# Mixture-of-experts rows sorted in two halves, the first scattered earlier, and tail rows of the shared expert paired

**Profile.** How to read it: one execution, slowest core, us unless ns; L and a number is a source line. 1 busy time by engine, 2 the same in 40 slices (tenths; PEclk the granted TensorE clock), 3 DMA queues, 4 the chain that set the end, 5 groups by cost and what they waited for, 6 DMA issues and landing times.

```text
span 422.6 us, 9797 instructions
## 1 busy us (share of the span) xinstructions
PE 383.8 (91%) x3833; PEld 233.5 (55%) x3834; DVE 235.4 (56%) x543; ACT 143.8 (34%) x296; POOL 145.5 (34%) x252
## 2 busy tenths in 40 slices
PE   3989899998999899999999999995899999999795
PEld 3445465665557566545734644642566666666353
DVE  3169465796879669621671652241255556556457
ACT  3476506552834432161043311011333333432010
POOL 8404101600430061020000056665356676766400
PEclk9999869999999999999999999999799999999789
DMA  8930200000000000089970012222533343321198
GB/s 269 290 127 5 101 3 2 2 5 2 2 2 5 3 0 5 2 266 299 273 185 2 0 52 93 90 86 93 150 94 109 91 113 111 95 77 38 35 324 272
DMA packets 32573, 39.83 MB, mean 94 GB/s; under 512 B 4231, under 2 KB 29202, under 8 KB 32532
## 3 DMA queue, kind: packets, MB, share of 16 engines
q1 hardware_dynamic: 29124, 30.74, 25.2%
q0 software_dynamic: 3408, 8.51, 5.7%
HBM read 23.24 MB, written 16.91 MB: 95 GB/s over the span
## 4 chain that ended last, share of the span: by engine, by line
PE 64%; DVE 12%; POOL 7%; issue 6%; ACT 5%; DMA 4%; SPq 0%; DVEq 0%; ACTq 0%; POOLq 0%
PE at_ps L1714 12%; PE work L1365 8%; POOL xs_sorted L596 7%; PE work L1398 5%; PE work L1379 4%; PE work L1735 4%; PE at_ps L1434 3%; PE work L1526 3%; PE work L1737 3%; DMA xs_sorted<-h2tok,pos_u 3%; PE at_ps L1398 2%; PE at_ps L1698 2%; PE work L1576 2%; PE o_even L1489 2%; PE at_ps L1576 1%
## 5 line engine op out<-in xcount | busy, mean ns | idle before, releaser
L596 POOL DMA_INDIRECT xs_sorted<-h2tok,pos_u x32 | 32.4, 1011 | 70.9 <-DVE pos_u L959 56.6
L1714 PE MATMUL at_ps<-arena 128*128 x156 | 55.8, 481 | 0.2 <-ACT arena L851 0.2
L625 POOL DMA_INDIRECT ys_tokens<-er_pos,goal_u x39 | 40.6, 1041 | 30.0 <-DVE er_pos L1289 23.6
L1031 DVE TENSOR_TENSOR hs<-work,hs 128x512 f32<-128x512 f32 (+1 forms) x24 | 16.6, 691 | 56.5 <-PE work L1365 45.5
L1379 PE MATMUL work<-sdn_sb,hs 128*128 128x256 f32 x192 | 47.6, 393 | 0.0
L645 ACT ACTIVATE hs<-work 128x512 f32<-128x512 f32 (+1 forms) x24 | 14.3, 596 | 93.9 <-PE work L1365 81.3
L555 POOL TENSOR_TENSOR sq<-sq,sg 128x512 f32<-128x512 f32 x8 | 10.0, 1275 | 103.3 <-issue 103.3
L1379 PEld LDWEIGHTS work<-sdn_sb,hs 128*128 128x128 f32 x192 | 34.0, 189 | 13.7 <-issue 10.4
L1365 PE MATMUL work<-h2T,sup_sb 128*128 128x512 f32 x80 | 36.1, 598 | 1.1 <-DVE hs L1031 0.7
L1714 PEld LDWEIGHTS at_ps<-arena 128*128 128x128 f32 x156 | 27.0, 193 | 15.1 <-issue 7.1
L855 ACT ACTIVATE arena<-at_ps 128x176 f32<-128x176 f32 x39 | 12.4, 318 | 58.9 <-PE at_ps L1714 58.9
(11 more groups left out here) (243 smaller groups left out, 742.6 us busy)
## 6 DMA issues: line engine op xcount, KB each, us to landing
xs_sorted<-state SPq DMA_DIRECT2D x10, 526.0 KB, 11.7
h2tok<-xs_sorted SPq DMA_DIRECT2D x20, 263.0 KB, 2.8
arena<-ys_tokens SPq DMA_DIRECT2D x8, 512.0 KB, 7.4
arena<-in_e_up SPq DMA_DIRECT2D x8, 352.0 KB, 5.9
x_sb<-in_x SPq DMA_DIRECT2D x4, 512.0 KB, 6.8
out_rows<-x_sb SPq DMA_DIRECT2D x16, 128.0 KB, 4.1
sup_sb<-in_s_up SPq DMA_DIRECT2D x2, 640.0 KB, 5.1
hs<-in_wmod SPq DMA_DIRECT2D x1, 1024.0 KB, 7.6
```

What stands on the lines that cost most here:

```text
L596: g.indirect_dma_start(out=xs_dram, out_offset=bass.IndirectOffsetOnAxis(ap=pos_u[:, k, t:t + 1], axis=0), in_=h2tok[:, t, :], in_offset=N ...
L625: g.indirect_dma_start(out=ys_dram, out_offset=bass.IndirectOffsetOnAxis(ap=goal_u[:, i:i + 1], axis=0), in_=yout[:, q % 2, u, :], in_offs ...
L1714: ins = t_.matmul(at_ps[2 + u % 2][:, 0:2 * FE], xT[:, u % 2, k * P:(k + 1) * P], eup[:, bass.ds(e, 1), k, :].rearrange("p a n -> p (a n)" ...
```

**Starting point.**

| What | us |
|---|---|
| median of three runs | 421.0 |
| profiled execution, its time / its span | 424.38 / 422.6 |
| TensorE matmul busy (PE) | 383.8 (91%) |
| DVE, POOL, ACT busy | 235.4, 145.5, 143.8 |
| shared down projections of four blocks (line 1379, listed x192) | 47.6 |
| the 32 scatters into the sorted buffer (line 596), busy on POOL | 32.4 |
| four up matmuls of an expert tile in the loop (chain, line 1714) | 1.19 to 1.38 |
| mean granted clock of TensorE | 0.97 |

**Reference program.**

```python
h = _layernorm(x, axis=-1) * (1 + cb) + sb
xf = h.reshape(-1, c)
probs = jax.nn.softmax(xf @ gate_w.T, axis=1)
top_p, top_i = jax.lax.top_k(probs, TOPK)                  # 2 of 8 experts
combine = jnp.zeros((n, E)).at[jnp.arange(n)[:, None], top_i].set(top_p)
h1 = jnp.einsum('nc,efc->enf', xf, expert_fc1)             # 176 hidden
h2 = jnp.einsum('nc,efc->enf', xf, expert_fc2)
out_e = jnp.einsum('enf,ecf->enc', jax.nn.silu(h1) * h2, expert_proj)
y = jnp.einsum('ne,enc->nc', combine, out_e)
s1, s2 = xf @ shared_fc1.T, xf @ shared_fc2.T              # 704 hidden
shared = jax.nn.silu(s1) * s2 @ shared_proj.T
y = y + jax.nn.sigmoid(xf @ shared_gate_w.T) * shared
x = x + gb * y
```

**Patch.** Each expert gets a region of its own of 2048 + 128 rows in the sorted buffer, so a row's place needs only the counts of the tokens before it. The tokens of blocks 0 and 1 are ranked and scattered in the last slot, those of blocks 2 and 3 after the last block is routed. A table gives the first row of every tile, and SyncE loads each tile by it, eight loads of 131 KB in place of four of 263 KB. Only the 128 rows behind each expert's last row, and eight spare tiles, are zeroed. All six up parts of block 3 now lie behind the expert loop. In the shared expert's last part of 64 hidden rows, the tokens' second half is kept on partitions 64 to 127, and two down matmuls of 64 rows, one on each half of the partitions, follow each other. From the last slot on, the PSUM banks of such units take four turns in place of two.

```diff
-XS_ROWS = ESLOTS * P
+ESTRIDE = TOK + P
+SPARE = ESLOTS - TOPK * TOK // P
+XS_ROWS = NE * ESTRIDE + SPARE * P
+NTH = NTILE // 2
...
-            units.append((key, 1 - units[-1][1] % 2))
+            units.append((key, (units[-1][1] + 1) % ring[-1]))
...
+        turn(*([("SD", blk, 0), ("SD", blk, 1)] if kind == "D" else [("SA", blk, i)] + [("SB", blk, i)][:i < FTS - 1]))
...
+    turn(("RX", NBLK - 2, 0), ("RK", 0, 0))
     fill(NBLK, "second")
+    ring.append(4)
...
-EARLY_UP = 4
+                for kind, n in (("U", FTS), ("D", 1)) for i in range(n)]
+EARLY_UP = 0
...
+            for r in range(0, P, FTAIL):
+                sp.dma_start(sdn_sb[r:r + FTAIL, FTS - 1, :], s_down[(FTS - 1) * P:FS, :]).then_inc(ld_sh, 16)
...
-            for i in range(ESLOTS // 4):
-                sp.dma_start(xs_dram[i * BLK:(i + 1) * BLK, :].rearrange("(t p) c -> p t c", p=P),
+            for i in range(0, SPARE, TPB):
+                r0 = NE * ESTRIDE + i * P
+                sp.dma_start(xs_dram[r0:r0 + TPB * P, :].rearrange("(t p) c -> p t c", p=P),
                              zero_row.unsqueeze(1).broadcast_to([P, TPB, HX])).then_inc(xs_zero, 16)
+            sp.wait_ge(end_ready, 1)
+            rreg = [sp.alloc_register(f"row{u}") for u in range(EGRP)]
+            sp.load(rreg, end_u[0:1, 0:NE])
+            for r in rreg:
+                end = sp.snap(r, min_val=0, max_val=XS_ROWS - P)
+                sp.dma_start(xs_dram[bass.ds(end, P), :], zero_row).then_inc(xs_zero, 16)
+            sp.wait_ge(row_ready, 1)
+            sp.wait_ge(xs_zero, 16 * (SPARE // TPB + NE))
             sp.wait_ge(xs_ready, 16 * TOPK * NTILE)
 
-            def load_pair(q, slot):
-
-                sp.dma_start(xt[:, slot, :, :],
-                             xs_dram[bass.ds(q * (2 * P), 2 * P), :].rearrange("(t p) c -> p t c", p=P)
-                             ).then_inc(ld_xt[slot], 16)
-
-            for q in range(XPAIRS):
-                load_pair(q, q)
+            def load_tile(u):
+
+                row = sp.snap(rreg[u], min_val=0, max_val=XS_ROWS - P)
+                sp.dma_start(xt[:, u // 2, u % 2, :], xs_dram[bass.ds(row, P), :]).then_inc(ld_xt[u // 2], 16)
+
+            sp.load(rreg, row_u[0:1, 0:EGRP])
+            for u in range(EGRP):
...
+                sp.load(rreg, row_u[0:1, bass.ds(grp * EGRP + EGRP, EGRP)])
+                for u in range(EGRP):
+                    if u % 2 == 0:
+                        sp.wait_ge(xt_full, grp * EGRP + u + 2)
+                        sp.wait_ge(goal_ready, grp * EGRP + u + 2)
+                    load_tile(u)
...
-            pool.wait_ge(xs_zero, 16 * (ESLOTS // 4))
-            pool.wait_ge(posu_ready, 1)
-            pool.wait_ge(h2tok_ready, NBLK)
-            for k in range(TOPK):
-                for t in range(NTILE):
-                    sent = k * NTILE + t
+            for hf in range(2):
+                pool.wait_ge(posu_ready, hf + 1)
+                pool.wait_ge(weights_ready, hf + 1)
+                pool.wait_ge(h2tok_ready, NBLK // 2 * (hf + 1))
+                for n in range(TOPK * NTH):
+                    k, t = n // NTH, hf * NTH + n % NTH
+                    sent = hf * TOPK * NTH + n
...
+            for jj in range(2):
+                ins = a.activation(hs[jj * m:(jj + 1) * m, f, 0:BLK // 2],
+                                   bank(("SA", blk, f))[0:m, jj * (BLK // 2):(jj + 1) * (BLK // 2)], ACT.Silu)
+            ins.then_inc(silu_done, 1)
...
+            def weight_exps(hf):
+                tl = slice(hf * NTH, (hf + 1) * NTH)
+                act.wait_ge(dlog_ready, 2 * hf + 2)
+                steps.did(a.activation(dlog[hf], dlog[hf], ACT.Exp))
+                steps.did(a.activation(pw[:, tl, :], dtop[:, tl, :], ACT.Exp))
+                steps.sync()
+                a.activation(dtop[:, tl, :], dtop[:, tl, :], ACT.Copy).then_inc(pexp_ready, 1)
...
+        def pick_experts(dve, v, steps, hf):
+
+            tl = slice(hf * NTH, (hf + 1) * NTH)
+            steps.did(v.tensor_copy(topf[:, :, tl], top8i[:, tl, 0:TOPK].rearrange("p t k -> p k t")))
             steps.sync()
             for k in range(TOPK):
-                steps.did(v.tensor_tensor(onehot[:, k, :, :], iota_f[:, 0:NE].unsqueeze(1).broadcast_to([P, NTILE, NE]),
-                                          topf[:, k, :].unsqueeze(2).broadcast_to([P, NTILE, NE]), ALU.is_equal))
-            steps.sync()
-            v.tensor_tensor(picked[:, :, :], onehot[:, 0, :, :], onehot[:, 1, :, :], ALU.add).then_inc(picked_ready, 1)
-            v.tensor_tensor(dlog[:, :, :], logits[:, :, 0:NE], top8[:, :, 0:1].broadcast_to([P, NTILE, NE]),
+                steps.did(v.tensor_tensor(onehot[hf][:, k, :, :], iota_f[:, 0:NE].unsqueeze(1).broadcast_to([P, NTH, NE]),
+                                          topf[:, k, tl].unsqueeze(2).broadcast_to([P, NTH, NE]), ALU.is_equal))
+            steps.sync()
+            v.tensor_tensor(picked[hf], onehot[hf][:, 0, :, :], onehot[hf][:, 1, :, :], ALU.add).then_inc(picked_ready, 1)
...
+        def token_weights(dve, v, steps, hf):
+
+            tl = slice(hf * NTH, (hf + 1) * NTH)
+            dve.wait_ge(pexp_ready, hf + 1)
...
+        def copy_ranks(dve, v, hf, bank_):
+
+            te = bank_[:, NTH * NE:2 * NTH * NE].rearrange("p (t e) -> p e t", t=NTH)
+            v.tensor_copy(tot[hf], te).then_inc(rank_read, 1)
+            v.tensor_copy(posf[hf], bank_[:, 0:NTH * NE].rearrange("p (t e) -> p t e", t=NTH)).then_inc(rank_read, 1)
...
+        def positions(dve, v, steps, hf):
+
+            dve.wait_ge(rank_read, 2 * hf + 2)
+            tl = slice(hf * NTH, (hf + 1) * NTH)
+            steps.did(v.tensor_tensor_scan(incl[hf].rearrange("p e t -> p (e t)"),
                                            rowreset[:, :, :].rearrange("p e t -> p (e t)"),
+                                           tot[hf].rearrange("p e t -> p (e t)"), 0.0, ALU.mult, ALU.add))
+            steps.sync()
+            steps.did(v.tensor_tensor(base[hf], incl[hf], tot[hf], ALU.subtract))
+            steps.sync()
+            steps.did(v.tensor_tensor(base[hf], base[hf], ebase[:, :].unsqueeze(2).broadcast_to([P, NE, NTH]), ALU.add))
+            steps.sync()
+            steps.did(v.tensor_tensor(posf[hf], posf[hf], base[hf].rearrange("p e t -> p t e"), ALU.add))
+            steps.did(v.tensor_tensor(ebase[:, :], ebase[:, :], incl[hf][:, :, NTH - 1], ALU.add))
+            steps.sync()
+            for k in range(TOPK):
+                steps.did(v.tensor_tensor(pprod[hf], onehot[hf][:, k, :, :], posf[hf], ALU.mult))
+                steps.sync()
+                steps.did(v.tensor_reduce(pos[:, k, tl], pprod[hf], AX_X, ALU.add))
+                steps.sync()
+            v.tensor_copy(pos_u[:, :, tl], pos[:, :, tl]).then_inc(posu_ready, 1)
...
+        def tile_tables(dve, v, steps):
+
+            v.tensor_copy(end_u[:, :], ebase[:, :]).then_inc(end_ready, 1)
+            steps.did(v.scalar_tensor_tensor(out=gap[:, :], in0=iota_f[:, 0:NE], scalar=-float(ESTRIDE), in1=ebase[:, :],
...
+                    steps.did(v.tensor_copy(iota_f[:, :], iota_i[:, :]))
+                    steps.sync()
+                    steps.did(v.tensor_scalar(ebase[:, :], iota_f[:, 0:NE], float(ESTRIDE), None, ALU.mult))
+                    pick_experts(dve, v, steps, 0)
...
+                    wait_unit(dve, ("RK", 0, 0))
+                    copy_ranks(dve, v, 0, bank(("RK", 0, 0)))
...
+                    positions(dve, v, steps, 0)
+                    token_weights(dve, v, steps, 0)
...
-            routing_a(dve, v, steps)
-            routing_b(dve, v, steps)
+            pick_experts(dve, v, steps, 1)
+            token_weights(dve, v, steps, 1)
+            dve.wait_ge(rank_full, 1)
+            copy_ranks(dve, v, 1, at_ps[1])
+            positions(dve, v, steps, 1)
+            tile_tables(dve, v, steps)
...
-            for f in range(EARLY_UP, FTS):
+            for f in range(FTS):
                 mult_up(NBLK - 1, f)
-            for n in range(NTILE // 2):
-                if n == NTILE // 2 - 3:
-                    add_scaled_down(0, False)
-                combine(n)
-            steps.sync()
-            add_scaled_down(1, True)
+                for n in ((), (), (0,), (1, 2), (3, 4), (5, 6))[f]:
+                    combine(n)
+            combine(NTILE // 2 - 1)
+            steps.sync()
+            for jj in range(2):
+                add_scaled_down(jj)
...
-        def shared_down(pe, t_, begin, blk, jj):
-            pe.wait_ge(hs_ready, FTS * (blk + 1) - (1 if jj == 0 else 0))
-            if blk == NBLK - 1 and jj == 0:
-                pe.wait_ge(sdn_scaled, 2)
-            o = begin(("SD", blk, jj))
+        def shared_down(pe, t_, begin, blk, between=lambda: None):
+
+            pe.wait_ge(hs_ready, FTS * (blk + 1) - 1)
+            if blk == NBLK - 1:
+                pe.wait_ge(sdn_scaled, 1)
+            o = []
+            for jj in range(2):
```

(129 more changed lines are left out.)

76 lines of the change are left out of this document (32 added, 44 removed).

**Predicted.** The prediction took TensorE to bound the kernel, busy 383.8 of 422.6 us. Its terms, 5 + 1.3 + 4 + 1 - 1 - 1.5, summed to about 9 us gained; it forecast 411.0 us, range 405.0 to 416.0.

**After the run.** Change in run time: -3.6%.

| | before | after |
|---|---|---|
| median of ten runs each | 421.95 us | 408.44 us |
| profiled execution, its time / its span | 424.38 / 422.6 us | 409.16 / 407.4 us |
| TensorE matmul busy | 383.8 us (91%) | 374.3 us (92%) |
| granted clock, mean | 0.97 | 0.974 |

The ratio is 0.9643 with a 95% interval of 0.9593 to 0.9693, so the change makes the kernel faster by 3.1 to 4.1%. Single executions of one kernel spread over up to 7 us, and their mean granted clock with them: 0.987 in the fastest execution of the changed kernel (403.89 us), 0.971 in the slowest (410.64). The profiled execution of the kernel with grouped tails was one of the slow ones, 412.24 us, where its other three took 405.6 to 409.42.

The account below looks back on a forecast made before the run.

Parts of the forecast that it names:

- The hole nearly closes, 5 us: Ahead of the experts: TensorE's 6.4 us wait for the first expert tile's load nearly goes, some 5 us gained.
- The 1.3 us hoped for behind the hole: First four expert matmuls behind that wait: 2.71 us there, at most 1.38 later in the loop; perhaps 1.3 us gained.
- Paired tails, 4 us: Down projections of four blocks: 16 of 96 matmuls are tails, 8 us; run side by side 4, so 4 us gained.
- Four turns of banks, 1 us: PSUM banks: four turns instead of two may give 1 us.
- The up parts only move: Last block's four up parts, 13.8 us, leave the filling before the experts and return in the tail, which cancels out.
- The 1 us charged for the late additions: End of the kernel: all four last additions now follow the last matmul, costing 1 us more.
- VectorE holds up the last slot by 1.5 us: Last slot: VectorE's routing of the first half may delay it by 1 to 2 us, summed as 1.5 us lost.

**Why the prediction was right in its direction and range, and where its sum was off.**

The forecast was 411 us with a range of 405 to 416; measured were 408.44. The direction and the main mechanism held: the wait for the first expert tile went, and the up parts only changed their place. The gain was 13.5 us in the medians (15.2 between the two profiled executions) where 8.8 had been summed; 421.0 less 8.8 is 412.2, so the forecast already lay below its own sum. Several terms were badly sized, and that the tails were worth so much was luck: most of their saving came from an effect that the sum did not have.

**The main cause.** Sending the first half of the rows in the last slot takes the scatter off the path, so that TensorE's own work, no longer the load of the first tile, sets when the experts start: 271.5 us in place of 297.4. With the first 16 scatters held back and nothing else changed the kernel took 427.65 us, 19.2 more than with them early, and TensorE stood 21.0 us ahead of the experts. The earlier start is not all gain: 13.7 us of the 25.9 are up parts that moved behind the experts. What is left is TensorE's wait and TensorE's work, both shorter. Along the chain the 15.2 us are: 8.2 from the down projections (four times 2.04), some 3.3 from waits for PSUM banks between the third up part of block 0 and the end of the filling (0.5, 1.95 and 0.9 in three stretches), 2.7 from the wait ahead of the experts, 1.3 and 0.5 behind the experts, less 0.8 by which the experts' loop was longer.

The pieces depend on each other. With each 64-row tail matmul put back behind its five full ones the kernel took 414.96 us, 6.5 more; with two turns of banks 415.24 us, 6.8 more. With the new tails alone, in the kernel that still waited for its scatters, it took 421.6 against 422.82 us. What each is worth when undone adds up to more than the whole. The earlier scatter with neither the new tails nor the four turns, and with the up parts left ahead of the experts, was not measured.

**"The hole nearly closes, 5 us": half right.** The hole is TensorE's wait ahead of the experts. The forecast's own times, TensorE done near 273 us and the tiles there near 276, leave 3 us of it and a gain of 3.4, not 5; and its rows (a first scatter at 246.25, half of 48.3 us, a load of 2.76) put the tiles at 273.2. The wait fell from 6.4 to 3.7 us, 2.7 gained. The tiles were expected near 276 us and were there at 265.5: with narrower operations, the ranking matmuls between two halves of a down projection and the tile tables moved behind the positions, the second half had its positions at 236.4 us in place of 245.3 (its scatters started at 236.72, the old ones at 246.25). Some 4.3 of these 8.9 us are TensorE's: it delivered the last block's logits that much sooner (VectorE copies them at 229.12, before at 233.39). What kept the hole open was not foreseen: behind the last down projection nothing is left to do while VectorE reads it out, until 270.4 us. With that wait put behind the first transposes, these started at 267.9 and the first up matmuls at 270.95 in place of 272.79. The 1.3 us hoped for behind the hole did not come: the first four up matmuls of the experts took 2.71 us again.

**"Paired tails, 4 us": mis-sized, and for the wrong reason.** A tail is a down matmul of the last 64 hidden rows; the forecast let two of them run side by side. It took one at the mean of all 96 matmuls, 0.5 us, and halved it. In the chain, 20 full matmuls take 8.63 us and the down projection before took 11.73, so a tail cost (11.73 - 8.63) / 4 = 0.78 us. Grouped behind the full ones it costs 1.92 / 4 = 0.48, and side by side 1.06 / 4 = 0.27. More than half of the saving (1.18 of 2.04 us per block) thus comes from not changing between 128 and 64 rows after every five matmuls, where the weight loads stop for 0.33 us each way. With the tails grouped but one after the other the kernel took 408.09 us, the same as with the pairs within the noise; in its trace the way from block 0's down projection to the experts is 1.5 us longer, not three times 0.86, because the half that is finished sooner is read out sooner, and behind the experts nothing is lost. Per block 2.04 us, in four blocks 8.2, is twice the forecast.

The Trainium skill, TensorEngine Tiling (Array Packing), section Tiling Modes, says that a change of tiling mode, not just of the tile, drains TensorE; the gaps of 0.33 us in the weight loads agree. The Trainium skill, TensorEngine Tiling (Array Packing), section Theoretical Speedup, gives up to twice the speed for a small dimension of 64 or less; 1.92 us against 1.06 for the four tails, 1.8 times, comes near it.

**"Four turns of banks, 1 us": too small.** Beside the waits seen before (some 3.3 us, most of it between the output projection's end and block 1's down projection: 23.2 us before, 21.25 after), they cover one that the change makes itself: a grouped down projection finishes both its banks at the end, and with two turns the next unit waits for the read-out. With two turns the kernel took 415.24 us, and from the third up part of block 0 to the first up part behind block 1's down projection 6.45 us more than with four (1.15 + 5.3).

**"The up parts only move": right.** The stretch from the last expert to the end grew from 25.0 to 34.85 us, 9.85: plus 13.7 for the up parts, less 2.04 for the last tails, 1.3 because the first eight up matmuls ran less long at the low clock (5.40 us in place of 6.74) and 0.5 at the very end. The 1 us charged for the late additions did not show: from the last matmul to the end it is 4.3 us, 4.8 before. **"VectorE holds up the last slot by 1.5 us"** was wrong: block 0's down projection starts 19.6 us after the second up part of that block (174.68 to 194.28), before 19.7 (175.08 to 194.77); VectorE's routing of the first half fitted into its idle time. The worry was not empty: with two turns of banks the last part of this stretch, from the third up part on, took 15.05 us against 14.39 before, with ScalarE's part of the routing in the chain; with four it took 13.90.

**What to carry to other kernels.**

Before pricing a saving on an engine, ask which wait ends last behind it: the same new tails brought 1.2 us (interval 0.3 to 4.1) while a scatter set the start of the next stage, and undoing them cost 6.5 us once it did not. When work that filled a wait is moved away, look for the second wait that it hid, here the read-out of the unit ahead of it. And short matmuls of another row count are best put together behind the full ones: that brought 1.18 us per block, and running them side by side 0.86 more, of which 1.5 us in all show in the trace; and units that finish together need banks enough for what follows.

**What the runs showed of the hardware.**

A single matmul of 64 rows between matmuls of 128 cost 0.78 us, where a full one of the same 256 columns cost 0.43: half the rows at nearly twice the price, with 0.33 us of missing weight loads on either side. Two on different halves of the rows run at the same time (four take 1.06 us, one after the other 1.92), as this timeline of the changed kernel shows:

```profile
237.89 0.48 PE L1464 MATMUL work<-sdn_sb,hs 64*128 64x256 f32 x1
237.90 0.48 PE L1464 MATMUL at_ps<-sdn_sb,hs 64*128 64x256 f32 x1
```

The first half's scatters shared the DMA engines with the loads of the expert weights and the zeroing (DMA share 0.98 from 194.3 to 207.6 us): behind the first eight, POOL waited 7.28 us for them to land, behind eight of the second half 2.56. It cost nothing, since there were 17.3 us to spare.

After the 3.7 us stand of TensorE the granted clock was 0.50, its lower level of 1.2 GHz, over the next 4.0 us, and 0.67 over the next 8.5: the first four up matmuls took 2.71 us, four later ones at 1.00 (2.4 GHz) 1.35. With the tails grouped one after the other, after a stand of 2.82 us, the 8.5 us were at 0.68 and the four took 2.71 again; in the kernel with the old tails, after a stand of 1.97 us, it stayed at 1.00 and they took 1.45.
